# Products on zeros behind the transposes in nine slots of round 0

**Trace summary.** The page is one execution under the profiler, slowest core; times in us unless marked ns, Lnnn a source line. Parts: engine busy times, 40 slices in busy tenths (PEclk is TensorE's granted clock), DMA queues, the critical chain, the costliest instruction groups (busy, mean ns, idle before and its releaser), DMA issues.

```text
span 609.1 us, 10613 instructions
## 1 busy us (share of the span) xinstructions
PE 512.2 (84%) x3535; PEld 381.8 (63%) x3535; DVE 539.2 (89%) x620; ACT 452.7 (74%) x896; POOL 482.6 (79%) x430
## 2 busy tenths in 40 slices
PE   6646669879897899879897999888997889889995
PEld 4434447754686457754686557764786459755772
DVE  3889899799899999999999998999999999998233
ACT  4798966986689946996689946997599747982341
POOL 2878759797989979897989979798899978892140
PEclk8655678999899998999899897999999999989998
DMA  6979103001221113111221112021111111000000
GB/s 213 377 274 321 42 19 104 28 26 36 71 71 53 34 37 81 50 62 36 71 71 53 35 37 70 18 69 36 36 37 53 34 36 36 26 11 0 1 37 36
DMA packets 22921, 41.71 MB, mean 68 GB/s; under 512 B 3265, under 2 KB 7617, under 8 KB 22866
## 3 DMA queue, kind: packets, MB, share of 16 engines
q1 hardware_dynamic: 21776, 40.85, 20.0%
q10 hardware_dynamic: 1090, 0.17, 0.2%
HBM read 36.68 MB, written 4.33 MB: 67 GB/s over the span
## 4 chain that ended last, share of the span: by engine, by line
ACT 39%; PE 35%; issue 13%; DVE 9%; DMA 2%; POOL 1%; SPq 0%; DVEq 0%; ACTq 0%; POOLq 0%
ACT psE L498 17%; PE psF L378 15%; PE psH L366 8%; PE psF L431 5%; ACT L498 4%; DVE acc L811 4%; ACT sg L552 4%; ACT sg L559 3%; ACT L559 3%; PE psF L386 2%; ACT hp L574 2%; DVE stage L854 2%; DVE h L797 1%; DMA x_chan<-in_x_chan 1%; ACT L526 1%
## 5 line engine op out<-in xcount | busy, mean ns | idle before, releaser
L797 DVE TENSOR_TENSOR_SCAN h<-psE,dBx 128x1024 f32<-128x1024 f32 x128 | 292.2, 2283 | 16.3 <-issue 7.2
L684 POOL TENSOR_TENSOR dBx<-u_chan,Bb 128x1024 f32<-128x1024 f32 x126 | 297.6, 2363 | 5.7 <-DMA Bb<-B_rows 3.8
L498 ACT ACTIVATE psE<-dt_chan,A 128x255 f32<-128x255 f32 x512 | 211.7, 465 | 14.9 <-DVE h L797 14.6
L366 PE MATMUL psH<-ident,h 128*128 128x128 f32 x1024 | 154.5, 292 | 45.9 <-DVE acc L811 40.0
L811 DVE SCALAR_TENSOR_TENSOR acc<-psH,C_tok,acc 128x512 f32<-128x512 f32 x240 | 167.0, 737 | 8.8 <-PE psH L366 8.5
L366 PEld LDWEIGHTS psH<-ident,h 128*128 128x128 f32 x1024 | 122.8, 150 | 77.4 <-DVE h L797 52.6
L378 PE MATMUL psF<-xh,wu 128*128 128x256 f16 x448 | 111.2, 290 | 29.7 <-DVE stage L854 14.3
L378 PE MATMUL psF<-xl,wu 128*128 128x256 f16 x448 | 110.9, 289 | 0.0
L431 PE MATMUL psF<-wd,hp 128*128 128x512 f16 x448 | 103.2, 379 | 0.5
L378 PE MATMUL psF<-xh,wg 128*128 128x256 f16 x448 | 100.5, 273 | 2.8 <-ACT sg L552 2.1
L378 PE MATMUL psF<-xl,wg 128*128 128x256 f16 x448 | 100.4, 272 | 0.0
(11 more groups left out here) (106 smaller groups left out, 465.1 us busy)
## 6 DMA issues: line engine op xcount, KB each, us to landing
Bb<-B_rows SPq DMA_DIRECT2D x63, 256.0 KB, 3.2
x_chan<-in_x_chan SPq DMA_DIRECT2D x8, 512.0 KB, 3.8
x_tok<-in_x SPq DMA_DIRECT2D x8, 512.0 KB, 5.1
out_y<-yb SPq DMA_DIRECT2D x16, 256.0 KB, 2.0
stage<-in_wg SPq DMA_DIRECT2D x2, 896.0 KB, 10.0
stage<-in_wu SPq DMA_DIRECT2D x2, 896.0 KB, 9.2
hp<-in_wg SPq DMA_DIRECT2D x2, 896.0 KB, 8.7
hp<-in_wu SPq DMA_DIRECT2D x2, 896.0 KB, 8.9
```

The lines of the kernel that those rows point to most:

```text
L366: last = nc.tensor.transpose(H[c][:, k * P:(k + 1) * P], h[:, j % 4, k, c * P:(c + 1) * P], ident[:])
L498: nc.scalar.activation(E[:, j % 2, k, 1:TU], dt_chan[:, q % 3, k, 1:TU], ACT.Exp, scale=A[:, k, n:n + 1]).then_inc(dA_ready, 1)
L684: nc.gpsimd.tensor_tensor(dBx[:, j % 4], u_chan[:, q % 2], Bb[:, j // 2 % 4, j % 2:j % 2 + 1, :].to_broadcast([P, KC, TU]), ALU.mult).then ...
L797: nc.vector.tensor_tensor_scan(h[:, j % 4].rearrange("p k t -> p (k t)"), E[:, j % 2].rearrange("p k t -> p (k t)"), dBx[:, j % 4].rearran ...
```

**Old kernel.**

- time, median of three: 610.84 us
- the profiled execution's own time: 610.85 us
- its span in the profile: 609.1 us
- VectorE busy: 539.2 us (89%)
- TensorE busy, matmul: 512.2 us (84%)
- GpSimd busy: 482.6 us (79%)
- ScalarE busy: 452.7 us (74%)
- mean granted TensorE clock: 0.927

**Reference program.**

```python
# scan block
xp = einsum('bld,rd->blr', x, x_proj_w)              # 16 dt + 16 B + 16 C rows
dt = softplus(einsum('blr,dr->bld', xp[..., :16], dt_proj_w) + dt_proj_b)
dA = exp(dt[..., None] * -exp(A_log));  dBx = dt[..., None] * B * x[..., None]
h_t = dA_t * h_{t-1} + dBx_t;  y_t = sum_n h_t[:, n] * C_t[n] + D * x_t
x = layernorm(x + y)
# feed-forward block, 1792 wide
g = x @ (gate_wq * gate_scale).T;  u = x @ (up_wq * up_scale).T
x = layernorm(x + (silu(g) * u) @ (down_wq * down_scale).T)
```

**Modification.** In slots 4 to 9 and 13 to 15 of round 0 TensorE gets an idle use of a PSUM bank: after the eight transposes of the slot it makes four float32 products of a 128x128 block of zeros with 256 columns of zeros. The result is not read. The nine uses also take part in the alternation of the two banks, so that from round 1 on every use lies in the other bank.

```diff
-IDLE_AT = tuple((r, s) for r in (NU - 2, NU - 1) for s in (0, 2))
+IDLE_AT = tuple((0, s) for s in (4, 5, 6, 7, 8, 9, 13, 14, 15))
+IDLE_AT += tuple((r, s) for r in (NU - 2, NU - 1) for s in (0, 2))
```

**Outcome.** Run time stayed within half a per cent, up by 0.35%.

The changed kernel takes 612.89 us (median of 20 executions, 609.74 to 615.81), beside 610.66 us for the kernel before (median of 20, 609.43 to 612.05). The ratio is 1.0035, with a 95% interval of 1.0021 to 1.005: slower by about 2 us. The second thing to see is the scatter. The kernel before keeps within 2.6 us, the changed one spreads over 6.1 us, and its quickest executions are about as quick as those of before.

A forecast was written before the change was run, and what follows sets the result against it. VectorE fills the middle slots of round 0; 1.6 us off its waits plus 0.6 at the turn is 2.2, less 0.5 for fillers, plus perhaps 0.6 for the second projection: 2.3 us gained, giving 608.5 us, range 606.4 to 610.9 us.

The forecast's parts named there:

- The fillers fit once the clock is up, and cost at most 0.5 us before.: Round 0: at full clock a slot needs 2.7 us of 3.5; slots 4 to 6 lose at most 0.5 us.
- The projection of slot 10 ends about 1.6 us earlier, ScalarE moves up by as much, and VectorE loses 1.6 us of its waits.: Round 0 from slot 10: faster projection moves ScalarE up, taking 1.6 us off VectorE's waits of 0.71 + 1.66 us.
- The transposes at the turn give back 0.6 us, and the second projection, being faster, perhaps 0.6 us more.: Turn from round 0 to round 1: faster transposes win 0.6 us, a faster projection in slot 0 perhaps 0.6.
- The gain carries to the end.: Later rounds: VectorE and ScalarE run on from there, so the 2.3 us gain should last to the end.
- The strongest way to the other side: fillers at half clock delay the next transposes, 613 us.: Slots 7-9, 13-15 of round 0: half-clock fillers delay transposes up to 1.6 us each; 3 us net, 613 us; slower: 0.10.
- The range.: Whole kernel: 606.4 to 610.9 us around the predicted 608.5 us.

The follow-up runs named there:

- changed, third: The changed kernel without an edit, its third traced execution: 614.83 us.

**Why the prediction was wrong.**

It forecast 608.5 us (606.4 to 610.9) and faster with a chance of 0.70; the change made the kernel slower, 612.89 us against 610.66, ratio 1.0035 (1.0021 to 1.005).

**The main cause.** The idle products (fillers) raise TensorE's clock in round 0, where little waits for its speed. A projection that ran at half clock and filled the wait for VectorE then runs at full clock, ends early and leaves a longer gap, and the clock falls in that gap or just behind it, before or under products that are waited for. The largest loss in one place comes at the turn, the change from round 0 to round 1. In an execution of 614.83 us the gap behind the projection there was 2.96 us (1.51 in the kernel before), the dt product took 3.78 us (1.99 before), and slots 0 to 4 of round 1 took 2.84 us more, while round 0 behind its slot 3 was 1.07 us shorter than before. Two of four traced executions of the changed kernel had this gap, of 2.96 and 2.97 us. With one filler more, in slot 11 of round 0, the kernel took 611.89 us, ratio 1.0013 (0.9998 to 1.0028); with another one at the turn, which cut the gap there to 1.24 us, it took 609.45 us, ratio 0.998 (0.9968 to 0.9992), and the scatter went from 5.2 to 2.7 us. The slowdown thus isn't the price of fillers; at least the part at the turn comes from a gap left open behind them.

**Its size.** In four traces of the changed kernel, against the first trace of the kernel before, the stretch from slot 3 of round 0 to round 1 was shorter by 0.32 us on average, the first four slots of round 1 longer by 0.98 us (two traces +2.4 and +2.8, one 0.0, one -1.3), and the rest longer by 1.04 us. That sums to 1.7 us, beside the 1.3 to 3.1 us of the timed interval. Against the mean of the two traces of the kernel before the three are -0.54, +1.64 and +1.16 us. So some half of the loss lies behind the turn.

Step by step:

- *The fillers fit once the clock is up, and cost at most 0.5 us before.* Right. From slot 4 to slot 11 VectorE's scans in all four traces kept the spacing of the kernel before to 0.02 us, even where one slot's fillers took 3.33 us, mostly at half clock. Their size at full clock was somewhat short: 1.89 us instead of 1.6, and with the transposes 3.0 us of the slot's 3.5 instead of 2.7.
- *The projection of slot 10 ends about 1.6 us earlier, ScalarE moves up by as much, and VectorE loses 1.6 us of its waits.* The first half is right: the projection took 1.93 us, ScalarE's copy behind it began 1.9 us earlier against the scans, and the scan of slot 12 came 0.8 us earlier. The second half failed in all four traces. The prediction held the clock at full from the first fillers on, though slots 10 to 12 have none. TensorE idled 1.98 us in slot 11, the clock fell 1.0 to 2.2 us after that idle time had ended, the dt product of slot 12 took 2.83 to 3.78 us instead of 1.99, and ScalarE waited 1.83 us for it in the trace of 611.73 us. With a filler in slot 11 the dt product took 1.99 us, VectorE's two waits gave back 1.26 us, still short of 1.6, and the time up to round 1 shrank by 1.91 us.
- *The transposes at the turn give back 0.6 us, and the second projection, being faster, perhaps 0.6 us more.* The first was 0.3 to 0.65 us. The second was the costliest mistake, a gain of 0.6 us where up to 2.84 us were lost: that projection isn't waited for as long as it ends before the scan does, so 1.5 us off its length bought only idle time, and with it the half clock.
- *The gain carries to the end.* What reaches slot 4 of round 1 does carry, but falls of the clock in later rounds add or take steps of up to 1.6 us at slot 4.
- *The strongest way to the other side: fillers at half clock delay the next transposes, 613 us.* The time came out near by luck, the mechanism didn't happen: no scan between slots 4 and 11 was late, and the late one in slot 14 waited for the slow dt product.
- *The range.* It was built around one course of the clock. Scatter itself was an effect of the change: 6.1 us from the quickest to the longest execution instead of 2.6.

**What stays open.** From slot 4 of round 1 on, the four traces of the changed kernel lose 0.56 to 1.55 us against the first of the kernel before, which runs the same work there. Where it is lost can be seen: in each of the eleven traces one of the falls in rounds 2 to 5 lasted 6.8 us instead of 3.4 (in one trace two). In the round that has the long one the scan of slot 4 comes 1.1 to 1.6 us later than with a short one. The kernel before had it in round 5, the changed kernel in round 4 twice, in round 2 once, and in rounds 2 and 5 once. A pause of 4.1 us for VectorE, put into round 1 of the kernel before, took away the fall of round 2 and widened the scatter to 7.4 us (610.31 to 617.74), so work of a few microseconds does change the falls. Whether they lie worse after the change on average, or four traces caught them so, the runs don't settle. The swapped banks are not what costs the time: fillers in slots 4 to 9 alone leave the banks as they were and took 611.49 us with a scatter of 5.8 us, and with the banks swapped by three late fillers the trace lost nothing behind slot 4 of round 1. The fastest kernel, 609.45 us, with eleven fillers, has them swapped too.

**What to carry to other kernels.**

Before warming TensorE, list the gaps that its faster work will leave, up to the next product that something waits for, and try filling those too; a product at half clock that nothing waits for may be what keeps the clock up. Here closing two gaps (slot 11, slot 0 of round 1) turned a ratio of 1.0035 into 0.998. Where a change touches the clock, take several traces and compare the starts of equal instructions stretch by stretch: one trace, an execution of 611.73 us, showed neither the 2.4 nor the 2.8 us lost at the turn in others.

**What the runs showed of the hardware.**

**Short falls of the clock, once a round, at the same wait of TensorE.** Windows of the changed kernel in its first trace (length, busy us of the engines, granted clock, DMA):

```profile
97.00:161.70 64.70, 56.54 (x414) 41.76 (x413) 60.15 (x64) 52.19 (x106) 54.80 (x42) 1.00 0.12 38
161.80:165.20 3.40, 3.40 (x19) 2.42 (x17) 3.40 (x3) 0.34 (x2) 2.98 (x3) 0.50 0.31 80
165.30:230.00 64.70, 56.79 (x417) 42.02 (x414) 61.62 (x71) 54.16 (x111) 58.69 (x56) 1.00 0.17 54
...
298.30:305.10 6.80, 6.00 (x29) 4.57 (x30) 4.51 (x4) 3.53 (x9) 6.25 (x5) 0.50 0.45 116
```

TensorE's clock is full (2.4 GHz) for 64.7 us, half (1.2 GHz) for 3.4 us, and full again; the falls of rounds 2 to 4 begin at 161.8, 230.1 and 298.3 us, 68.3 us from one to the next; TensorE was busy in all of the stretch at 161.8 us, at half clock. That looks like a rhythm of the chip, but the falls follow the work: when the work had slipped by 1.6 us in round 4, the next fall came after 71.7 us, at 370.0 us. In rounds 2 to 5, once in each, TensorE waits 1.1 us (0.75 us in one case) between the dt product and the first tiles of the feed-forward, for ScalarE's copy of the dt product. In the kernel before these waits stand 68.8 to 68.9 us apart. In ten of eleven traces each of the four rounds has its fall there, begun between 0.2 us before the start of that wait and 1.9 us after it; in the trace with the pause in round 1 three of the four have. Here is round 2 in four traces:

| trace | the wait begins | the clock falls |
|---|---|---|
| kernel before | 160.6 us | 162.2 us |
| changed, third | 163.6 us | 164.7 us |
| change and slot 11 | 157.8 us | 158.1 us |
| before, pause in round 1 | 160.9 us | no fall |

The first tile in the second and in the third of these, one row from each trace, with the wait before it:

```profile
164.67 0.36 PE L379 MATMUL psF<-xh,wu 128*128 128x256 f16 x1 [1.12 <-ACT dt_chan L521]
158.88 0.40 PE L379 MATMUL psF<-xh,wu 128*128 128x256 f16 x1 [1.12 <-ACT dt_chan L521]
```

Idle time alone doesn't make a fall. In round 5 of the kernel before the clock fell at 367.03 us, at the end of the dt product, and in the 4 us ahead of it TensorE had been busy for 3.73:

```profile
363.00:367.00 4.00, 3.73 (x20) 2.67 (x20) 3.46 (x6) 3.19 (x10) 3.92 (x5) 1.00 0.23 54
```

The changed kernel's fall at 298.3 us lasted 6.8 us and the scan of slot 4 of round 4 was 1.6 us later than in the kernel before, whose fall there was the short one:

```profile
298.80:302.20 3.40, 2.81 (x14) 1.95 (x15) 3.40 (x4) 1.01 (x3) 3.40 (x3) 0.50 0.15 47
```

What in this stretch of a round makes the clock fall, and what makes a fall long, the runs don't show.

**One kernel, several courses of the clock.** Behind slot 11 the clock went back to half at 62.8, 63.3, 65.8 and 63.6 us in the four traces of the changed kernel, which is 34.2, 34.8, 35.5 and 34.4 us after the scan of slot 3, though the work between was the same; and the turn at 85 us was at full clock in two and at half in two. The Trainium skill, page "TensorE: Matmul & The Clock Gate", Part 1 (The HAM clock gate), says that the monitor of TensorE's activity runs freely and doesn't restart with a kernel, so that the point of transition varies from run to run; the four traces agree that it varies.
